# The step semaphore of a three-layer graph kernel, raised on a drain instruction instead of on the last matmul

## The chip, the cores and the metric

The kernel runs on one core of a Trainium2 chip. The core has five engines with instruction streams of their own: TensorE (matmul; the profile calls it PE, and its weight loads PEld), VectorE (DVE), ScalarE (ACT), GpSimd (POOL) and SyncE (SP), which issues transfers. They meet through semaphores. The metric is the time of one execution on the device in microseconds (us). TensorE's clock has two levels, 2.4 and 1.2 GHz; the profile gives the granted clock as 1.00 and 0.50.

## The reference, cut to what matters

There are 6250 nodes with 256 features, 100000 edges sorted by destination, 32 attributes for an edge, and three relations.

```python
ew = edge_attr @ edge_w + edge_b
inv_cnt = [1.0 / jnp.maximum(jax.ops.segment_sum(m, dst, num_segments=n), 1.0) for m in rel_masks]
for l in range(3):
    residual = x
    msg = jax.nn.relu(x[src] * ew)
    out = jnp.zeros((n, D), dtype=x.dtype)
    for i in range(3):
        h = jax.ops.segment_sum(msg * rel_masks[i][:, None], dst, num_segments=n)
        h = h * inv_cnt[i][:, None]
        out = out + h @ weights[l, i]
    out = out + x @ roots[l] + biases[l]
    x = residual + jax.nn.relu(out)
return _layernorm(x_in + x)
```

## The kernel before

**Tiles and steps.** The edges are cut into 782 tiles of 128, and two tiles make a step, so a layer has 391 steps (`NP`); the nodes are cut into 49 blocks of 128 (`NB`). All engines run the same hand-written order: for each layer `l` and each step `q` every engine does its part, and a few parts run ahead or behind by a fixed number of steps. The chain for a pair of tiles is: GpSimd gathers the source rows of each tile into the ring `xg` of 12 tiles (L635); TensorE multiplies the edges' attributes by the edge weights (`edge_weights`, four matmuls, L811); VectorE multiplies the gathered rows by them (L1119); ScalarE applies the relu (L715); TensorE collects the messages into sums of nodes with a selector matrix `S` (`collect`, eight matmuls, L830); VectorE adds these sums into the accumulator `acc` (L1001, twice).

**TensorE's step.** In step `q` TensorE does `edge_weights` for pair `q + 1`, then, in the steps where they are due, `mix` for a block (four matmuls, L879, in four steps of a block), `turn_x` (transposes of a block, L854), and in layer 0 also `count` (L842) and `attr_turn` (four transposes of attributes, L784), and last `collect` for pair `q - 1`. In layer 0 `collect` begins with two small bf16 matmuls that count edges (L825). Each of these parts begins with waits of its own: `edge_weights` for VectorE's multiply of two pairs before (`s_m`) and for the attributes, `collect` for ScalarE's relu (`s_r`) and for VectorE's adds and selectors, `attr_turn` and `turn_x` for copies that ScalarE makes of what TensorE turned before (`s_xc`, `s_atc`). The profile numbers layers from 1 in what follows: layer 1 is `l == 0`.

**The step semaphore.** At the end of every step in which TensorE has work, the last matmul of the step raises `s_step` by one. All others count steps with it: VectorE's multiply waits for the step that weighed its pair (`weighed`), VectorE's add for the step that collected it (`collected`), VectorE's block operations for a mix (`mixed`), ScalarE's copies for a turning, SyncE's loads of attributes for a step that has used the buffer, and GpSimd's gather for the step that collected the pair which had its place in the ring:

```python
def gather(l, j):
    n = l * NT + j
    if n >= XR:
        eng.wait_ge(s_step, collected((n - XR) // 2))
```

Between layers GpSimd waits until the new node rows are stored. TensorE waits for no step of its own. A step's length is thus set by whichever of the engines or transfers is last, and the ring lets gathers run up to six steps ahead of `collect`.

Of the kernel before, what the change touches and what calls it, by code (L numbers as in the profile page):

```python
# [59 lines left out]
def gnn_program(nc, x_in, src, dst, edge_attr, edge_type, weights, roots, biases, edge_w, edge_b, due, out):  # L60
# [34 lines left out]
    def rows(k):  # L95

        return 128 if blocks[k] < NB - 1 else NLAST

    def tiles_of(g):
        return 4 if g < NG - 1 else NT - 4 * (NG - 1)  # L100

    def ring(l, i, depth, per):

        n = l * per + i
        return n % depth, n // depth + 1

    ctx = ExitStack()
    with ctx:
# [3 lines left out]
        def sem(name):  # L112
            return ctx.enter_context(nc.semaphore(name))
# [73 lines left out]
        s_step, s_m, s_r, s_S, s_acc = (sem(n) for n in ("s_step", "s_m", "s_r", "s_S", "s_acc"))  # L187
# [23 lines left out]
        def uses(l, i, depth, per):  # L211

            return len(range(i, l * per, depth))
# [5 lines left out]
        def starting(q, lag):  # L219

            return [k for k in range(NB) if starts[k] + lag == q]
# [6 lines left out]
        def turn_step(k):  # L228

            return starts[k] - (2 if k < NB - 2 else 4)  # L230

        def mix_step(l, k, m):

            if k == NB - 2:
                return starts[k] + (-1, 0, 1, 1)[m]
            if m == 0 and k == NB - 1:
                return turn_step(k) + 2
            return starts[k] + (2 * m if wide(l, k) else 1 + m)

        def products(k, m):  # L240

            b = pD[m // 2] if k < NB - 1 else pE[m // 2]
            return b[0:rows(k), 256 * (m % 2):256 * (m % 2) + 256]

        def acc_by(k):

            return min(NT, 2 * (starts[k] - 2))

        def slot(l, j):

            return 4 * ((l * NQ + j // 4) % (SR // 4)) + j % 4
# [3 lines left out]
        def tensor_works(l, q):  # L255

            return (0 <= q + 1 < NP or 0 <= q - 1 < NP or (l == 0 and (bool(starting(q, 1)) or q % 2 and 1 <= (q + 3) // 2 < NG))
                    or any(q == turn_step(k) for k in range(NB))
                    or any(q == mix_step(l, k, m) for k in range(NB) for m in range(R + 1)))
# [491 lines left out]
        def _(eng):  # L751
# [27 lines left out]
            def attr_turn(g):  # L779
                eng.wait_ge(s_lo, g + 1)  # L780
                eng.wait_ge(s_atc, g)
                eng.wait_ge(s_xc, turned[0])
                for i in range(tiles_of(g)):
                    last = eng.transpose(pT[0:64, 128 * i:128 * i + 128], hs[:, g % 3, i, :], ident[:, :])  # L784
                return last
# [8 lines left out]
            def edge_weights(l, q):  # L794
                Q = l * NP + q
                g = q // 2
                sl, times = ring(l, g, TR, NG)
                if q % 2 == 0:
                    if l == 0:
                        eng.wait_ge(s_atc, g + 1)  # L800
                    else:
                        eng.wait_ge(s_at[sl], 16 * (times - uses(1, sl, TR, NG)))
                if Q >= 2:
                    eng.wait_ge(s_m, Q - 1)
                if l and q == 0:
                    eng.wait_ge(s_f0, NB * l)
                    eng.wait_ge(s_f1, NB * l)
                for i in range(2):
                    c = 256 * (q % 2) + 128 * i
                    for p in range(2):  # L810
                        last = eng.matmul(pE[Q % 2][:, 256 * i:256 * i + 256], at[:, sl, c:c + 128],  # L811
                                          wsb[:, p, :], start=(p == 0), stop=(p == 1))
                return last

            def collect(l, q):
                V = l * NP + q
                eng.wait_ge(s_r, V + 1)
                if V >= 2:
                    eng.wait_ge(s_acc, 2 * (V - 1))
                eng.wait_ge(s_S, q // 2 + 1 + l * NQ)  # L820
                if l == 0:
                    eng.wait_ge(s_ob, q // 2 + 1)
                    eng.wait_ge(s_oh, 2 * V + 2)
                    for i in range(2):
                        eng.matmul(pA[V % 2][:, 384:384 + HW], oh_a[:, (2 * V + i) % AR, :],  # L825
                                   oh_b[:, slot(l, 2 * q + i), :], start=(i == 0), stop=(i == 1))
                for i in range(2):
                    n = 2 * V + i
                    for h in range(2):
                        last = eng.matmul(pA[V % 2][:, 192 * i + 96 * h:192 * i + 96 * h + 96],  # L830
                                          xg[:, n % XR, 128 * h:128 * h + 128], S[:, slot(l, 2 * q + i), :],
                                          start=True, stop=True)
                return last

            def count(k):

                if k == 0:
                    eng.wait_ge(s_df, 4)
                else:
                    eng.wait_ge(s_inv, 2 * k - 1)  # L840
                eng.wait_ge(s_cn, min(NP, starts[k] - 1))
                return eng.matmul(pH[:, 4 * (k % 2):4 * (k % 2) + 3], diff[:, :],  # L842
                                  cnt[:, 3 * blocks[k]:3 * blocks[k] + 3], start=True, stop=True)

            def turn_x(l, k):
                K, n = NB * l + k, rows(k)
                eng.wait_ge(s_xl[K % XB], 16 * (K // XB + 1))
                if K:
                    eng.wait_ge(s_xc, K)
                if l == 0:  # L850
                    eng.wait_ge(s_atc, min(NG, turn_step(k) // 2 + 2))
                    turned[0] += 1
                for h in range(2):
                    last = eng.transpose(pT[:, 128 * h:128 * h + n], xblk[0:n, K % XB, 128 * h:128 * h + 128],  # L854
                                         ident[0:n, 0:n])
                return last

            def mix(l, k, m):

                K, n = NB * l + k, rows(k)  # L860
                o = products(k, m)
                if k == NB - 1 and m == 0:
                    eng.wait_ge(s_m, (l + 1) * NP)
                if m == 0:
                    eng.wait_ge(s_xc, K + 1)
                if m == 0 and 0 < k < NB - 1:
                    eng.wait_ge(s_f0, K)
                if m == 0:
                    if k == 0:
                        eng.wait_ge(s_w, 80 * (l + 1))  # L870
                if m == 1:
                    eng.wait_ge(s_acc, l * NT + acc_by(k))
                if m == 2 and 0 < k < NB - 1:
                    eng.wait_ge(s_f1, K)
                for h in range(2):
                    r = m - 1
                    a = (acc[:, h, 384 * blocks[k] + r:384 * blocks[k] + r + 3 * (n - 1) + 1:3] if m
                         else xT[:, K % XT, 128 * h:128 * h + n])
                    last = eng.matmul(o, a, W[:, 2 * (r % 4) + h, :], start=(h == 0), stop=(h == 1))  # L879
                return last  # L880

            def fast():
                for l in range(L):
                    for q in range(-3, end):
                        if 0 <= q + 1 < NP:
                            last = edge_weights(l, q + 1)
                        if l == 0:
                            for k in starting(q, 1):
                                last = count(k)
                        for k in range(NB):  # L890
                            for m in range(R + 1):
                                if q == mix_step(l, k, m):
                                    last = mix(l, k, m)
                        if l == 0 and q % 2 and 1 <= (q + 3) // 2 < NG:
                            last = attr_turn((q + 3) // 2)
                        for k in range(NB):
                            if q == turn_step(k):
                                last = turn_x(l, k)
                        if 0 <= q - 1 < NP:
                            last = collect(l, q - 1)  # L900
                        if tensor_works(l, q):
                            last.then_inc(s_step, 1)

            both(eng, "tensor", fast)


# [265 lines left out]
```

## Time and profile before

| | |
|---|---|
| median of 3 runs | 3130.73 us (3129.75 to 3136.15) |
| the profiled execution | 3129.66 us, span 3127.9 us |
| TensorE busy | 2628.8 us, 84%, 18430 matmuls |
| TensorE weight loads | 2436.6 us, 78% |
| GpSimd busy | 2288.8 us, 73% |
| VectorE busy | 2145.7 us, 69% |
| ScalarE busy | 1266.7 us, 40% |
| mean granted clock | 0.953 |

The span runs from the first to the last instruction of the one profiled execution. Gathers of layer 1 run from 37 to 1061 us, those of layer 2 from 1090 to 2087, those of layer 3 from 2106 to about 3107. Ends of matmuls are modelled by the profile, and matmuls overlap, so a group of eight takes less than eight times one. A timeline row merges consecutive instructions of one line; its bracket is the idle time of the engine ahead of it and what ended it.

### The profile page before, as it was taken

The numbers are of one execution on the slowest core, as the hardware profiler recorded it, in microseconds if no ns is written. First come the engines' busy times: TensorE is split into PE (matmuls) and PEld (weight loads), VectorE is DVE, ScalarE is ACT, GpSimd is POOL, SyncE is SP. The second block draws the span as 40 slices with busy tenths as digits, with TensorE's granted clock in tenths as the row PEclk, the third lists the DMA queues.
The fourth block names the chain that finished last, engine by engine and source line by source line (L and its number), as shares of the span: only waits on it lengthen the run. The fifth ranks groups of instructions, "written<-read, shape, count | busy, mean of one in ns | idle before, by whom it ended". The sixth has DMA issues, their size and how long they took to land. (4 is left out here: it accounts for less than half of the span.)

```text
span 3127.9 us, 59660 instructions
## 1 busy us (share of the span) xinstructions
PE 2628.8 (84%) x18430; PEld 2436.6 (78%) x18430; DVE 2145.7 (69%) x5997; ACT 1266.7 (40%) x2700; POOL 2288.8 (73%) x2368
## 2 busy tenths in 40 slices
PE   6988888888888788888888888877888888888887
PEld 5888888888888677787877777877778787777786
DVE  6777777767677556666666666656666766677676
ACT  6666666656566422223322323322232322223222
POOL 7777777667677477777777777757777777777775
PEclk9999999999999989989999999989998999999999
DMA  5555555555555354544445445445455555555553
GB/s 140 153 152 153 152 155 144 146 143 150 142 152 150 102 147 139 145 138 145 143 142 145 143 141 145 144 120 149 145 148 148 147 148 149 148 150 153 149 152 109
DMA packets 318632, 450.88 MB, mean 144 GB/s; under 512 B 155997, under 2 KB 205803, under 8 KB 318315
## 3 DMA queue, kind: packets, MB, share of 16 engines
q0 software_dynamic: 112608, 307.65, 34.9%
q1 hardware_dynamic: 205706, 139.36, 15.7%
q8 instruction: 156, 2.56, 0.3%
q14 instruction: 162, 1.32, 0.1%
HBM read 401.96 MB, written 44.82 MB: 143 GB/s over the span
## 5 line engine op out<-in xcount | busy, mean ns | idle before, releaser
L635 POOL DMA_INDIRECT xg<-x,idx x1564 | 1517.8, 970 | 525.0 <-issue 417.0
L715 ACT ACTIVATE xg<-xg 128x512 f32<-128x512 f32 x1173 | 740.2, 631 | 1822.2 <-DVE xg L1119 1815.2
L1119 DVE TENSOR_TENSOR xg<-xg,bank 128x512 f32<-128x512 f32 x1173 | 805.1, 686 | 907.4 <-DMA xg<-x,idx 430.7
L830 PE MATMUL bank<-S,xg 128*128 128x96 f32 x9384 | 1329.0, 287 | 93.1 <-DVE acc L1001 75.8
L830 PEld LDWEIGHTS bank<-S,xg 128*128 128x128 f32 x9384 | 1229.9, 201 | 157.5 <-ACT xg L715 114.9
L811 PE MATMUL bank<-wsb,at 128*128 128x256 f32 x4692 | 891.3, 314 | 260.1 <-DVE xg L1119 218.4
L635 POOL DMA_INDIRECT xg<-in_x_dram,idx x782 | 755.8, 966 | 288.9 <-issue 205.5
L811 PEld LDWEIGHTS bank<-wsb,at 128*128 128x128 f32 x4692 | 671.2, 201 | 321.0 <-issue 206.4
L1001 DVE TENSOR_TENSOR acc<-acc,bank 128x192 f32 x2346 | 811.9, 346 | 26.0 <-DVE acc L1001 14.9
L879 PE MATMUL bank<-W,acc 128*128 128x256 f32 x1764 | 479.8, 396 | 4.6 <-DVE acc L1001 2.7
L879 PEld LDWEIGHTS bank<-W,acc 128*128 128x128 f32 x1764 | 379.4, 255 | 7.0 <-DVE acc L1001 3.4
L982 DVE TENSOR_TENSOR S<-iota,kr 128x384 f32<-128x384 bf16 x588 | 327.2, 556 | 0.1
L732 ACT ACTIVATE oh_a<-iota,lo 128x128 bf16<-128x128 bf16 x782 | 265.9, 388 | 0.0
L1018 DVE SCALAR_TENSOR_TENSOR t<-bank,inv,t 128x256 f32<-128x256 f32 x441 | 209.3, 475 | 2.4 <-PE bank L879 2.1
L784 PE MATMUL bank<-ident,hs 128*64 128x128 f32 x782 | 120.5, 277 | 64.8 <-ACT xT L723 64.8
L879 PE MATMUL bank<-W,xT 128*128 128x256 f32 (+1 forms) x588 | 161.8, 400 | 0.5 <-DVE t L1018 0.5
L784 PEld LDWEIGHTS bank<-ident,hs 128*64 128x64 f32 x782 | 82.5, 117 | 74.6 <-DVE hs L920 72.8
L879 PEld LDWEIGHTS bank<-W,xT 128*128 128x128 f32 (+1 forms) x588 | 109.6, 203 | 10.7 <-issue 0.7
L686 ACT ACTIVATE at<-bank 64x512 fp32r<-64x512 f32 x196 | 112.4, 573 | 0.1
L854 PE MATMUL bank<-ident,xblk 128*128 128x128 f32 (+1 forms) x294 | 61.0, 291 | 47.1 <-ACT at L686 47.1
L825 PEld LDWEIGHTS bank<-oh_b,oh_a 128*128 128x128 bf16 x782 | 72.8, 98 | 24.8 <-issue 2.2
L739 ACT ACTIVATE acc<-zcol 128x768 f32<-128x768 f32 (+1 forms) x98 | 81.4, 830 | 16.7 <-PE bank L879 9.0
(87 smaller groups left out, 733.9 us busy)
## 6 DMA issues: line engine op xcount, KB each, us to landing
at<-attr_t SPq DMA_DIRECT2D x390, 128.0 KB
xg<-x,idx POOLq DMA_INDIRECT x1564
attr_t<-at SPq DMA_DIRECT2D x195, 128.0 KB
xg<-in_x_dram,idx POOLq DMA_INDIRECT x782
hs<-in_edge_attr_dram SPq DMA_DIRECT2D x195, 64.0 KB
x<-t SPq DMA_DIRECT2D x96, 128.0 KB
xblk<-x SPq DMA_DIRECT2D x96, 128.0 KB
xblk<-in_x_dram SPq DMA_DIRECT2D x48, 128.0 KB
```

The source lines that it names most:

```text
L635: eng.indirect_dma_start(out=xg[:, n % XR, :], out_offset=None, in_=xs[l], in_offset=bass.IndirectOffsetOnAxis(ap=idx[:, tile(j):tile(j) + ...
L686: eng.activation(at[0:64, g % TR, 0:w], pT[0:64, 0:w], ACT.Copy).then_inc(s_atc, 1)
L715: eng.activation(v, v, ACT.Relu).then_inc(s_r, 1)
L732: eng.activation(oh_a[:, j % AR, :], iota[:, 1:129], ACT.Sign, bias=lo[:, tile(j):tile(j) + 1]).then_inc(s_oh, 1)
L784: last = eng.transpose(pT[0:64, 128 * i:128 * i + 128], hs[:, g % 3, i, :], ident[:, :])
L811: last = eng.matmul(pE[Q % 2][:, 256 * i:256 * i + 256], at[:, sl, c:c + 128], wsb[:, p, :], start=(p == 0), stop=(p == 1))
L830: last = eng.matmul(pA[V % 2][:, 192 * i + 96 * h:192 * i + 96 * h + 96], xg[:, n % XR, 128 * h:128 * h + 128], S[:, slot(l, 2 * q + i), : ...
L879: last = eng.matmul(o, a, W[:, 2 * (r % 4) + h, :], start=(h == 0), stop=(h == 1))
L982: eng.tensor_tensor(S[:, at4:at4 + w, :], iota[:, 1:WK + 1].unsqueeze(1).to_broadcast([128, w, WK]), kr[:, c:c + w].unsqueeze(2).to_broadc ...
L1001: eng.tensor_tensor(a, a, pA[V % 2][:, 192 * i:192 * i + 192] .rearrange("p (h w) -> p h w", h=2), ALU.add).then_inc(s_acc, 1)
L1018: return eng.scalar_tensor_tensor(tt, products(k, m), inv[0:n, 3 * blocks[k] + r:3 * blocks[k] + r + 1], tt, ALU.mult, ALU.add)
L1119: eng.tensor_tensor(v, v, pE[Q % 2][:, :].rearrange("p (i d) -> p i d", i=2), ALU.mult).then_inc(s_m, 1)
```

## The change

The step semaphore is no longer raised by the last matmul of a step. A drain instruction on TensorE's queue stands behind it, and this one raises the semaphore. The functions that build the parts return their last instruction as before; it is not used any more in the loop.

```diff
                 for l in range(L):
                     for q in range(-3, end):
                         if 0 <= q + 1 < NP:
-                            last = edge_weights(l, q + 1)
+                            edge_weights(l, q + 1)
...
-                                    last = mix(l, k, m)
+                                    mix(l, k, m)
...
                         if 0 <= q - 1 < NP:
-                            last = collect(l, q - 1)
+                            collect(l, q - 1)
                         if tensor_works(l, q):
-                            last.then_inc(s_step, 1)
+                            eng.drain().then_inc(s_step, 1)
```

## Rows read from the trace of the kernel before

**Rows 1.** The page: the span, and busy time by engine.

```profile
span 3127.9 us, 59660 instructions
PE 2628.8 (84%) x18430; PEld 2436.6 (78%) x18430; DVE 2145.7 (69%) x5997; ACT 1266.7 (40%) x2700; POOL 2288.8 (73%) x2368
```

**Rows 2.** Windows of the three layers: length, busy time and count by engine, clock, DMA.

```profile
core 0: us, PE busy (x) PEld busy (x) DVE busy (x) ACT busy (x) POOL busy (x), PEclk, DMA share, GB/s
37.00:1061.00 1024.00, 890.17 (x7066) 831.02 (x7066) 743.82 (x2437) 640.16 (x1630) 742.28 (x770) 0.99 0.56 149
1090.00:2087.00 997.00, 844.32 (x5522) 779.41 (x5523) 654.61 (x1592) 292.35 (x483) 757.58 (x782) 0.94 0.49 143
2106.00:3107.00 1001.00, 837.32 (x5537) 777.90 (x5537) 688.75 (x1823) 291.24 (x530) 759.90 (x782) 0.94 0.51 149
```

**Rows 3.** The page's groups: busy us, mean ns of one, idle before.

```profile
L635 POOL DMA_INDIRECT xg<-x,idx x1564 | 1517.8, 970 | 525.0 <-issue 417.0
...
L811 PE MATMUL bank<-wsb,at 128*128 128x256 f32 x4692 | 891.3, 314 | 260.1 <-DVE xg L1119 218.4
```

**Rows 4.** GpSimd's waits in layer 2: us in total, times, longest us.

```profile
POOL xg L635 <- issue: 207.9, 682, 0.3
POOL xg L635 <- PE bank L830: 30.2, 99, 0.3
```

**Rows 5.** Waits of all engines in layer 1 (37 to 1061 us).

```profile
DVE xg L1119 <- PE bank L830: 231.2, 200, 3.3
...
POOL xg L635 <- PE bank L830: 79.8, 108, 2.2
...
PE bank L784 <- ACT xT L723: 64.3, 47, 1.4
...
PE bank L854 <- ACT at L686: 45.8, 47, 2.0
...
PEld bank L811 <- ACT at L686: 21.2, 37, 1.0
...
PEld bank L811 <- issue: 10.7, 23, 0.9
```

**Rows 6.** Timeline of layer 1 from 500 us.

```profile
502.17 1.11 PE L830 MATMUL bank<-S,xg 128*128 128x96 f32 x8
...
503.06 0.72 PE L811 MATMUL bank<-wsb,at 128*128 128x256 f32 x4
...
503.41 0.69 DVE L1119 TENSOR_TENSOR xg<-xg,bank 128x512 f32<-128x512 f32 x1 [0.52 <-PE bank L830]
```

**Rows 7.** Lines L830 and L1159 (start of the program): durations in ns, min/median/max.

```profile
L830 PE MATMUL bank<-S,xg x9384: 243/275/508, 33.1 to 3111.7; 128*128 128x96 f32 x200
...
L1159 PEldq DRAIN  x1: 8/8/8, 0.3 to 0.3; - x1
L1159 POOLq DRAIN  x1: 187/187/187, 0.4 to 0.4; - x1
```

**Rows 8.** Timelines of layer 2 from 1499 us and of layer 3 from 3091 us.

```profile
1499.76 0.72 PE L811 MATMUL bank<-wsb,at 128*128 128x256 f32 x4
...
1500.31 1.03 PE L830 MATMUL bank<-S,xg 128*128 128x96 f32 x8
...
1501.12 0.72 PE L811 MATMUL bank<-wsb,at 128*128 128x256 f32 x4
...
1506.33 1.20 PE L811 MATMUL bank<-wsb,at 128*128 128x256 f32 x4
...
1507.33 1.86 PE L830 MATMUL bank<-S,xg 128*128 128x96 f32 x8
...
3091.16 0.69 DVE L1119 TENSOR_TENSOR xg<-xg,bank 128x512 f32<-128x512 f32 x1 [1.15 <-DMA xg<-x,idx]
...
3091.97 0.54 PEld L811 LDWEIGHTS bank<-wsb,at 128*128 128x128 f32 x4 [0.92 <-issue]
```

**Rows 9.** Groups of TensorE in layer 1 (37 to 1061 us).

```profile
L811 PE MATMUL bank<-wsb,at 128*128 128x256 f32 x1536 | 281.6, 306 | 22.1 <-ACT at L686 15.2 <-issue 6.9
```

**Rows 10.** Waits of TensorE's weight loads in layer 2 (1090 to 2087 us).

```profile
PEld bank L811 <- issue: 76.5, 88, 4.0
...
PEld bank L811 <- DVE xg L1119: 54.0, 68, 3.1
PEld bank L811 <- DMA at<-attr_t: 7.5, 1, 7.5
```

**Rows 11.** Waits in layer 3 (2106 to 3107 us).

```profile
DVE xg L1119 <- DMA xg<-x,idx: 235.3, 179, 11.4
...
PEld bank L811 <- issue: 119.2, 116, 4.8
...
PEld bank L811 <- DVE xg L1119: 15.9, 30, 1.2
```

**Rows 12.** Windows around one stretch of low clock, columns as in rows 2.

```profile
1502.70:1506.10 3.40, 1.72 (x13) 1.41 (x13) 2.96 (x8) 0.88 (x2) 2.49 (x4) 1.00 0.52 149
1506.10:1509.50 3.40, 3.40 (x18) 3.40 (x18) 2.29 (x6) 1.01 (x2) 2.59 (x3) 0.50 0.60 170
1509.50:1512.90 3.40, 2.87 (x24) 2.59 (x24) 1.31 (x3) 0.63 (x1) 2.69 (x3) 1.00 0.57 163
```

More of the change, by code:

```diff
@@ L885, in fast @@
                         if 0 <= q + 1 < NP:
-                            last = edge_weights(l, q + 1)
+                            edge_weights(l, q + 1)
                         if l == 0:
                             for k in starting(q, 1):
-                                last = count(k)
+                                count(k)
                         for k in range(NB):
@@ L892, in fast @@
                                 if q == mix_step(l, k, m):
-                                    last = mix(l, k, m)
+                                    mix(l, k, m)
                         if l == 0 and q % 2 and 1 <= (q + 3) // 2 < NG:
-                            last = attr_turn((q + 3) // 2)
+                            attr_turn((q + 3) // 2)
                         for k in range(NB):
                             if q == turn_step(k):
-                                last = turn_x(l, k)
+                                turn_x(l, k)
                         if 0 <= q - 1 < NP:
-                            last = collect(l, q - 1)
+                            collect(l, q - 1)
                         if tensor_works(l, q):
-                            last.then_inc(s_step, 1)
+                            eng.drain().then_inc(s_step, 1)
             both(eng, "tensor", fast)
```

## The prediction

> **What bounds the kernel now.** I read the page first: TensorE is busy 84% of the span, GpSimd 73%, VectorE 69% [rows 1]. The share alone would name TensorE. The windows of the three layers say more [rows 2]. In layers 2 and 3 GpSimd issues 782 gathers in 997 and 1001 us. One gather takes 0.97 us [rows 3], and about 0.30 us of "issue" follows it: 207.9 us over 682 waits, while its waits for TensorE are 99 of 0.3 us each, no longer than an issue gap [rows 4]. So 757.6 us busy and 782 x 0.302 = 236 us between them make 994 of 997 us: in layers 2 and 3 the rhythm is GpSimd's, 2.54 us for the two gathers of a step, and TensorE (844 of 997 us busy, 85%) follows it.
>
> Layer 1 is different. Its 770 gathers would need 742.3 + 770 x 0.302 = 975 us, and it takes 1024 [rows 2]. The waits of GpSimd show why: TensorE holds it 108 times for 79.8 us, up to 2.2 us [rows 5]; 47 us of these lie above the 0.30 us that stands there anyway. TensorE is busy 890 of 1024 us there, and its idle 134 us is nearly all forced: 64.3 us before the turning of edge attributes (47 times, waiting for ScalarE) and 45.8 us before the turning of a block (47 times) [rows 5]. VectorE waits in layer 1 for TensorE, 231 us, and hardly for a gather. So in layer 1 whatever TensorE loses is lost by all.
>
> **What the change removes and adds.** The increment leaves the last matmul, and a drain carries it. No operand, buffer or count moves; every waiter of the step semaphore (VectorE's multiply, add and selectors, ScalarE's copies, GpSimd's gathers, SyncE's reloads) waits for the same step as before. The moment of the release changes little: today it follows the last matmul's completion, and the drain also ends when that matmul completes. VectorE today starts 0.13 us after the modelled end of a step's last matmul (502.17 + 1.11 = 503.28, start at 503.41) [rows 6]; the drain can add a few tens of ns.
>
> What it costs lies behind it: TensorE's next instruction. Behind the drain are queued the four attribute products of the next step (L811), its mixes and turnings, and its collect. Today these run straight on: the eight collect products of a step end by the model at 503.28, and the next step's first product started at 503.06, 0.22 us earlier [rows 6]. One L830 matmul lasts 0.275 us in the median [rows 7], but eight take 1.11 us, so one follows the other by (1.11 - 0.275) / 7 = 0.12 us: matmuls overlap, and the drain takes the overlap away once a step.
>
> **The price of one drain.** It is not in the trace as a drain behind matmuls, so I bound it. Below: TensorE restarts at the modelled end itself, 0.22 us. Above: completion as late as the 0.13 us after which VectorE has already started; then a restart, 0.12 us, which is what passes between the end of VectorE's multiply (3091.16 + 0.69 = 3091.85) and the first weight load that waited for it (3091.97) [rows 8]; then the drain itself, at most the 0.19 us that GpSimd's drain behind its first fills took [rows 7]. That is 0.22 + 0.13 + 0.12 + 0.19 = 0.66 us. TensorE's own drain at the start of the program, with nothing in flight, took 8 ns [rows 7], and it is the engine in question; so I take it as nearly free and completion in the middle, 0.05 us: 0.22 + 0.05 + 0.12 = 0.39 us a step. Where TensorE is idle ahead of L811 anyway, for longer than this, the drain costs nothing.
>
> The Trainium skill, PSUM — Partial Sum Buffer, section "Engine vs sequencer instructions", says that a drain waits for the engine to go fully idle; no row here shows one behind matmuls. Another rule of the Trainium skill gives a smaller bubble. TensorE: Matmul & The Clock Gate, section "Single matmul latency", puts a single warm matmul at (398 + N) / 2.4 ns against a gap of N / 2.4 + 2.5 in a stream, so about 0.16 us is what a lone one cannot hide. The rows say at least 0.22. By the page's 0.16, carried through the terms below, the whole would be an estimated +70 us and 3200 us, by the rows +170.
>
> **The sum, layer by layer.** Layer 1 has 1536 / 4 = 384 steps [rows 9]. TensorE's weight load sat idle ahead of L811 in 37 + 23 = 60 of them [rows 5], so 324 run straight on: 324 x 0.39 = 126 us. Part comes back: the 94 forced waits for ScalarE (64.3 and 45.8 us) run from the end of an earlier step, which the drain hardly moves, while TensorE arrives 0.39 us later, so each is shorter by that: 94 x 0.39 = 37 us. Net +90 us, all on the path.
>
> Layer 2 has 391 steps, with idle ahead of L811 in 88 + 68 + 1 = 157 [rows 10]: 234 x 0.39 = 91 us of new bubbles. Layer 3: idle in 116 + 30 = 146 of 391 [rows 11]: 245 x 0.39 = 96 us. Here there is cover: TensorE is idle 997 - 844 = 153 and 1001 - 837 = 164 us, mostly for gathers that land late (VectorE waits up to 11.4 us for one [rows 11]). With the bubbles TensorE would have 935 of 997 and 933 of 1001 us to do, 94 and 93%. If late gathers were spread evenly, GpSimd would keep its rhythm and nothing would show. They come in bursts, and after one TensorE has to catch up: today a step without a mix needs 0.55 + 0.81 = 1.36 us at full clock (1501.12 less 1499.76 [rows 8]) against a rhythm of 2.54; mixes bring the mean to 844 / 391 = 2.16. With 0.39 on top it is 2.55, no faster than the gathers come. The bounds are 0 (all absorbed) and 91 + 96 = 187 us (nothing). I take two fifths, as 94% is nearer to a saturated engine than to a free one, but every late gather still hides bubbles: 36 + 38 = 74 us. When the cover is gone, what comes late next is GpSimd: the ring of 12 tiles is full, and a gather waits for the step that frees its tile.
>
> The remaining 15 or so steps (start, between layers, end) give 15 x 0.39 = 6 us. Sum: 90 + 74 + 6 = +170 us. The profiled execution took 3129.66 us (its span is 3127.9), and the median shown is 3130.73, 1 us more, so both give **3300 us**.
>
> **Rivals.**
> The drain is nearly free (chance 0.06). For it: 8 ns for TensorE's own. The Trainium skill, VectorE: DVE Perf Modes, section "The DRAIN you can't avoid", calls short drains of about 12 ns boilerplate on every engine. By rows: of 4692 / 4 = 1173 steps with edge products [rows 3] and some 15 without, 324 + 234 + 245 + 15 = 818 run straight on; at 8 ns they give 7 us, 3137 us. Against it: that row had nothing in flight, and the drain has to outlast 0.22 us of overlap here.
>
> Layers 2 and 3 absorb everything (0.15): only layer 1 and the ends pay, 96 us, 3226 us. For it: 153 us of idle. Against it: the bursts.
>
> The clock stays low for longer (0.18). TensorE falls to half clock (0.50, 1.2 GHz) in stretches of some us and comes back at once while it is solidly busy: 3.40 of 3.40 us busy at 0.50 from 1506.1, at 1.00 before and afterwards [rows 12]. A drain puts holes even into a saturated stretch. If low stretches last three times as long, layers 2 and 3, at a mean clock of 0.94 or about 12% of the time low [rows 2], would be low in 36%. At half clock L811 takes 1.20 us for 0.72 and L830 1.86 for 1.03 to 1.11 [rows 6, 8], so about 0.4 of a low us is lost: 0.24 x 1998 x 0.4 = 190 us more, 3490 us. Against it: the same late gathers hurt less once TensorE lags behind.
>
> Faster (0.03), by one mechanism: the sequencer's increment reaches VectorE and ScalarE sooner than the matmul's. The place would be the 94 forced waits of layer 1; at most the 0.13 us could be gained on each, 12 us, 3118 us. It decides only if TensorE restarts within 0.03 us of where it does now, since 324 x 0.04 us already uses the 12 us up. The 0.22 us of overlap speak against it.
>
> **How the numbers follow.** My forecast has 0.58. With a bubble of 0.22 us the sum is 51 + 42 + 3 = 96 us, 3226 us; with 0.66 us it is 152 + 126 + 10 = 288, 3418 us (layers 2 and 3 at two fifths), and 152 + 316 + 10 = 478, 3608 us, if they absorb nothing. The absorbing rival is at 3226 and the clock's at 3490. A range of 3195 to 3440 leaves out the free drain and the gain below (0.09, with a very short bubble) and most of the clock's case above. Within 0.2%, some 6 us, is what a measurement here cannot tell from no change: slower 0.92, same 0.05 (most of the free drain's case), faster 0.03.
>
> **What would show it.** Right: some 1173 + 15 drains on TensorE's sequencer, each lasting until the last matmul is through; weight loads of L811 idle ahead in nearly every step rather than 60 of 384 in layer 1; TensorE's busy time about the same, near 2630 us, in a longer span; GpSimd waiting for TensorE in layers 2 and 3 with waits well over 0.3 us; VectorE waiting less for gathers there. Layer 1 should grow from 1024 to about 1114 us, layers 2 and 3 from about 1000 to about 1035 each. Wrong: L811 starting within 0.1 us of the modelled end of L830; VectorE's start after L830 moved by more than 0.1 us; a mean clock well under 0.94 in layers 2 and 3, or under 0.95 in layer 1, which would make the clock the cause.

## The result

The changed kernel takes 3219.25 us in the median of 8 runs (3212.06 to 3230.98), the kernel before 3130.24 (3127.23 to 3136.15): 89 us more, a ratio of 1.0291 with a 95% interval of 1.0271 to 1.0311. I had forecast 3300 us in a range of 3195 to 3440. The direction holds; the size that I forecast is nearly twice what came. The profiled execution took 3226.82 us, with a span of 3225.1.

The page of the changed kernel, first its span and its busy times:

```profile
span 3225.1 us, 60849 instructions
PE 2787.5 (86%) x18430; PEld 2500.9 (78%) x18430; DVE 2147.4 (67%) x5997; ACT 1267.6 (39%) x2700; POOL 2267.3 (70%) x2368
```

There are 60849 - 59660 = 1189 more instructions than before [rows 1]: the drains. Their row, and that of the wait instruction at L804, which is spoken of below (durations in ns, min/median/max):

```profile
L902 PEldq DRAIN  x1189: 358/1762/4417, 26.7 to 3212.6; - x199
L804 PEldq EVENT_SEMAPHORE  x585: 51/51/51, 29.8 to 3199.0; - x195
```

Next, the windows of its three layers (length, busy time and count by engine, clock, DMA share, GB/s):

```profile
37.00:1163.40 1126.40, 991.66 (x7069) 880.42 (x7068) 746.37 (x2435) 640.40 (x1626) 730.91 (x770) 0.95 0.52 135
1194.00:2185.00 991.00, 863.07 (x5498) 780.84 (x5499) 650.29 (x1586) 291.45 (x482) 752.60 (x782) 0.93 0.50 144
2208.00:3199.50 991.50, 866.91 (x5515) 785.54 (x5516) 686.08 (x1815) 290.01 (x528) 753.33 (x782) 0.93 0.51 150
```

Against [rows 2] layer 1 grew by 102 us, and layers 2 and 3 are 6 and 10 us shorter. These two differences say no more than that nothing was lost: over all the profiles of kernels with at most one drain a step, layers 2 and 3 took between 989.5 and 1003.5 us. The whole loss is layer 1's. The timeline of the changed kernel there shows two step boundaries, one of each kind:

```profile
503.81 1.11 PE L830 MATMUL bank<-S,xg 128*128 128x96 f32 x8
505.07 0.69 DVE L1119 TENSOR_TENSOR xg<-xg,bank 128x512 f32<-128x512 f32 x1 [1.62 <-PEq L902]
505.12 0.54 PEld L811 LDWEIGHTS bank<-wsb,at 128*128 128x128 f32 x4 [0.37 <-issue]
505.15 0.71 PE L811 MATMUL bank<-wsb,at 128*128 128x256 f32 x4 [0.23 <-issue]
...
506.34 1.11 PE L830 MATMUL bank<-S,xg 128*128 128x96 f32 x8
...
507.52 0.54 PEld L811 LDWEIGHTS bank<-wsb,at 128*128 128x128 f32 x4 [0.24 <-issue]
507.53 0.74 PE L811 MATMUL bank<-wsb,at 128*128 128x256 f32 x4
```

The collect products end by the model at 504.92 and 507.45, and the next step's first product starts at 505.15 and 507.53, 0.23 and 0.08 us later; before it started 0.22 us earlier [rows 6]. So the bubble is 0.45 us on one kind of boundary and 0.30 on the other, 0.38 in the mean. The two are typical: over all 384 steps of layer 1 in the trace, the first product starts 0.08 us after the modelled end in 192, 0.23 in 185, and later in the other 7. The longer kind leads into steps in which edge_weights waits on a second semaphore, with a wait instruction of its own (the row of L804 above). That this instruction makes the 0.15 us, and that the queue of matmuls hid it before, is read from the coincidence; no run took it out alone. VectorE's multiply starts at 505.07, 0.15 us after the modelled end, against 0.13 before: the release itself hardly moved.

The waits of layer 1 after the change, and GpSimd's in layer 2 (us in total, times, longest):

```profile
POOL xg L635 <- PEq L902: 246.0, 283, 2.7
...
PEld bank L811 <- issue: 97.6, 326, 0.5
...
PE bank L784 <- ACT xT L723: 41.9, 47, 1.0
...
PE bank L854 <- ACT at L686: 30.5, 47, 1.3
PEld bank L811 <- ACT at L686: 22.4, 58, 0.7
```

```profile
POOL xg L635 <- issue: 202.2, 664, 0.3
POOL xg L635 <- PEq L902: 35.8, 117, 0.5
```

In layer 1 the waits of GpSimd for TensorE went from 79.8 [rows 5] to 246 us, and L902 is the drain. In layer 2 they are still no longer than an issue gap, but for one or two. So the drain opens the same gaps in every layer (0.08 and 0.23 us behind the modelled end in layers 2 and 3 as well), and only one layer becomes longer by them.

### The profile page after: what moved, and what is told of

Same layout as the page of the kernel before. It is cut to its first block and busy times, and to the rows that moved or that the text cites. A ratio compares the mean times of both kernels' runs of the same rounds, so it can differ in the third digit from the quotient of the medians.

```text
span 3225.1 us, 60849 instructions
## 1 busy us (share of the span) xinstructions
PE 2787.5 (86%) x18430; PEld 2500.9 (78%) x18430; DVE 2147.4 (67%) x5997; ACT 1267.6 (39%) x2700; POOL 2267.3 (70%) x2368
## 5 line engine op out<-in xcount | busy, mean ns | idle before, releaser
L830 PE MATMUL bank<-S,xg 128*128 128x96 f32 x9384 | 1324.0, 287 | 28.2 <-DVE acc L1001 20.0
L830 PEld LDWEIGHTS bank<-S,xg 128*128 128x128 f32 x9384 | 1244.2, 202 | 61.0 <-ACT xg L715 31.4
L811 PE MATMUL bank<-wsb,at 128*128 128x256 f32 x4692 | 896.0, 315 | 302.3 <-DVE xg L1119 123.4
L811 PEld LDWEIGHTS bank<-wsb,at 128*128 128x128 f32 x4692 | 665.2, 199 | 483.2 <-issue 387.0
L635 POOL DMA_INDIRECT xg<-in_x_dram,idx x782 | 745.1, 953 | 402.6 <-PEq L902 246.0
L879 PE MATMUL bank<-W,xT 128*128 128x256 f32 (+1 forms) x588 | 177.3, 430 | 0.5 <-DVE t L1018 0.5
L784 PE MATMUL bank<-ident,hs 128*64 128x128 f32 x782 | 123.6, 283 | 42.0 <-ACT xT L723 41.9
L879 PEld LDWEIGHTS bank<-W,xT 128*128 128x128 f32 (+1 forms) x588 | 118.3, 219 | 13.0 <-issue 0.7
L784 PEld LDWEIGHTS bank<-ident,hs 128*64 128x64 f32 x782 | 84.1, 119 | 52.9 <-DVE hs L920 51.0
L1086 DVE TENSOR_TENSOR cnt<-cnt,bank 128x12 f32<-128x12 f32 x391 | 60.7, 155 | 53.0 <-PEq L902 53.0
```

The source lines that it names most:

```text
L635: eng.indirect_dma_start(out=xg[:, n % XR, :], out_offset=None, in_=xs[l], in_offset=bass.IndirectOffsetOnAxis(ap=idx[:, tile(j):tile(j) + ...
```

## The experiments

Theory A: the only cost is TensorE's restart behind the drain; it is paid where TensorE sets the pace (layer 1) and taken in by TensorE's idle time where GpSimd does (layers 2 and 3).

**1 and 2. The change in one part of the layers only.**

```diff
-                            eng.drain().then_inc(s_step, 1)
+                            (last if l else eng.drain()).then_inc(s_step, 1)    # drains in layer 1
+                            (eng.drain() if l else last).then_inc(s_step, 1)    # drains in layers 2 and 3
```

> Drains at the steps of layer 1 only, increments on the last matmul in layers 2 and 3. Theory A (the bubble behind each drain, about 0.38 us, is paid in layer 1, where TensorE sets the pace, and is covered by TensorE's idle time in layers 2 and 3): 85 to 105 us slower than before, the whole effect of the change (+89 by the medians); layer 1 near 1127 us, layers 2 and 3 as before. Rival B (layers 2 and 3 pay too, and their pace in the one profile is chance): 55 to 75 us slower, so that 20 us or more are left for the other half.

> Drains at the steps of layers 2 and 3 only. Theory A: within 8 us of before (3122 to 3138), TensorE's idle time ahead of the edge products takes in all 479 bubbles, GpSimd's waits for TensorE stay at 0.3 us. Rival B: 15 to 40 us slower.

Drains in layer 1 alone: 3225.06 us against 3132.38 for the kernel before on the same chip, ratio 1.0300 (1.0277 to 1.0324). Drains in layers 2 and 3 alone: 3129.5 us, ratio 0.999 (0.9978 to 1.0003). The first has the whole effect, the second none, as theory A had it. Layer 1 of the first run's profile:

```profile
37.00:1150.80 1113.80, 977.72 (x7073) 869.32 (x7072) 746.51 (x2435) 640.99 (x1628) 731.07 (x769) 0.97 0.52 136
```

**3. Release or restart.** The increment back on the matmul, a drain without one behind it.

```diff
-                            eng.drain().then_inc(s_step, 1)
+                            last.then_inc(s_step, 1)
+                            eng.drain()
```

> The increment is back on the last matmul of every step, and a drain without an increment stands behind it: TensorE is held up as in the changed kernel, the release is that of the kernel before. Theory A (all of the loss is TensorE's restart): 3210 to 3230 us, as the changed kernel. Rival C (the later release of the waiting engines, some 0.02 us a step in the traces, is multiplied by the loop between the engines): 3195 us or less.

3219.63 us, ratio 1.0283 (1.0256 to 1.0311), the changed kernel's time. The move of the increment has no cost that this run can tell; the drain behind it makes the loss.

**4. What a drain costs by itself.**

```diff
+                            eng.drain()
                             eng.drain().then_inc(s_step, 1)
```

> Two drains behind every step, the increment on the second. Theory A (a drain costs the overlap that it takes away and next to nothing itself, so the second, on an empty engine, costs 0.01 to 0.06 us in each of 384 steps of layer 1): 3222 to 3245 us. Rival D (the drain has a fixed cost of its own of 0.15 us or more, which the first one pays as well): 3275 us or more.

3264.11 us, ratio 1.0408 (1.0381 to 1.0436): above what theory A allowed and below the rival. The second drain (line L903) with the engine empty, and a step boundary of layer 1:

```profile
L903 PEldq DRAIN  x1189: 13/13/141, 29.2 to 3257.4; - x199
```

```profile
503.63 1.11 PE L830 MATMUL bank<-S,xg 128*128 128x96 f32 x8
505.04 0.71 PE L811 MATMUL bank<-wsb,at 128*128 128x256 f32 x4 [0.30 <-issue]
```

The row says 13 ns, but L811 now starts 0.30 us after the modelled end (504.74 to 505.04) where one drain made it 0.23, so a second drain costs 0.07 us with what lies between two sequencer instructions. 384 x 0.07 = 27 us of the 45 us over run 3 are that. In the profiles of the two runs layer 1 took 1150 and 1113 us, 37 us more: 30 us of it are idle time of TensorE and 7 us busy time, at a clock of 0.96 for 0.97. If the first drain costs as an instruction what the second does, which was not measured, some 0.07 of its 0.38 us are that, and the rest is the overlap and the restart.

**5 and 6. How much layers 2 and 3 can take.** A drain more ahead of collect, in every step of layers 2 and 3, then in every second one.

```diff
                         if 0 <= q - 1 < NP:
+                            if l:                # half the dose: if l and q % 2:
+                                eng.drain()
                             collect(l, q - 1)
```

> The changed kernel with one more drain, without an increment, ahead of collect in every step of layers 2 and 3. In the profile after TensorE is busy 864 and 867 of 991 us there, idle some 128 and 124. A second bubble of 0.3 to 0.45 us in 391 steps is 120 to 175 us a layer, more than is left. Theory A (layers 2 and 3 absorb because TensorE has idle time left, and only as much as is left): 3280 to 3370 us, GpSimd's waits for TensorE in these layers well over 0.3 us, TensorE idle for late gathers hardly at all. Rival F (GpSimd's rhythm covers more than TensorE's idle time shows, as the bubbles are not on any path there): under 3240 us.

> The changed kernel with the additional drain ahead of collect in every second step of layers 2 and 3, half the dose of the run with it in every step, which cost 61 us in each of these layers. About 195 x 0.4 = 80 us of bubbles a layer against 124 to 128 us of idle time. Theory A (TensorE's idle time takes in what fits, and the loss begins only where it ends): layers 2 and 3 within 15 us each of the changed kernel's 991, 3210 to 3245 us. Rival I (the loss grows in proportion from the first bubble on, as my prediction had it with two fifths): 25 to 35 us a layer, 3270 to 3290 us.

Every step: 3349.11 us, ratio 1.0720 (1.0664 to 1.0776), inside theory A's range. Every second: 3251.8 us against 3138.52 on the same chip, ratio 1.0374 (1.0347 to 1.0401), 7 us above theory A's range and 18 below the proportional rival's. The kernel before was slower on this chip, though (3138.52 us): against it the half dose costs 113 us, 24 more than the changed kernel's 89. Windows of layers 2 and 3, first of the full dose, then of the half:

```profile
1177.00:2229.00 1052.00, 911.12 (x5472) 751.91 (x5472) 651.25 (x1581) 290.35 (x480) 745.02 (x782) 0.97 0.47 135
2259.00:3312.00 1053.00, 910.33 (x5472) 751.15 (x5472) 687.07 (x1807) 288.46 (x525) 747.69 (x782) 0.97 0.49 141
```

```profile
1190.00:2188.20 998.20, 874.54 (x5497) 756.87 (x5497) 649.39 (x1585) 291.35 (x482) 754.88 (x782) 0.96 0.49 143
2212.50:3216.00 1003.50, 881.61 (x5500) 763.78 (x5501) 684.04 (x1813) 289.46 (x527) 754.67 (x782) 0.95 0.51 148
```

One bubble a step costs a layer nothing, one and a half cost 7 and 12 us over the changed kernel, two cost 61 us in each. The 7 and 12 by themselves are hardly outside what layers differ by from profile to profile; with the 24 us of the medians behind them they are a small loss. That is a cover with an end, not a share: half of the extra dose does not cost half of 61. VectorE's waits in layer 3 of the full dose show the cover used up; of 179 waits for a gather [rows 11] one is left:

```profile
DVE xg L1121 <- PEq L904: 353.3, 338, 2.9
DVE xg L1121 <- DMA xg<-x,idx: 11.4, 1, 11.4
```

**7 and 8. Take away layer 1's forced waits.** TensorE's collect ahead of the two turnings in a step, without the drain and with it.

```diff
+                        if 0 <= q - 1 < NP:
+                            last = collect(l, q - 1)
                         if l == 0 and q % 2 and 1 <= (q + 3) // 2 < NG:
                             last = attr_turn((q + 3) // 2)
                         for k in range(NB):
                             if q == turn_step(k):
                                 last = turn_x(l, k)
-                        if 0 <= q - 1 < NP:
-                            last = collect(l, q - 1)
```

> The kernel before with TensorE's collect ahead of attr_turn and turn_x in the step, no drain. It takes the 110 us of waits for ScalarE in layer 1 behind the 1.1 us of collect. Theory A (layer 1 is TensorE's, and these waits are on its path; GpSimd's 975 us is the floor of the layer): 25 to 47 us faster, 3085 to 3107 us, GpSimd's waits over 0.3 us gone. Rival G (the waits only move to collect, or layer 1 is bound by the loop over VectorE and ScalarE): within 10 us of before.

> The same order with the drain of the changed kernel. Theory A: the waits that are left there (41.9 and 30.5 us in layer 1) go as well, but the bubbles stay on TensorE's path: 45 to 75 us faster than the changed kernel, 3145 to 3175 us, and 40 us or more slower than the same order without the drain. Rival H (the drain's loss comes through these forced waits and the low clock behind them): within 25 us of the same order without the drain.

Without the drain: 3072.4 us against 3129.62, ratio 0.983 (0.9781 to 0.9879), 57 us faster and better than both kernels. With it: 3119.72 us, ratio 0.9964 (0.9946 to 0.9982), 47 us slower than without. Layer 1 of the two, in this order:

```profile
37.00:1010.50 973.50, 883.05 (x7083) 826.53 (x7084) 745.50 (x2441) 642.08 (x1632) 739.18 (x769) 0.99 0.58 156
```

```profile
37.00:1049.60 1012.60, 947.04 (x7069) 828.14 (x7069) 747.48 (x2435) 640.55 (x1625) 733.90 (x769) 0.99 0.57 150
```

Layer 1 without the drain is at GpSimd's rhythm, 973.5 us where the prediction put it at 975. With the drain it is 1012.6, so TensorE is again the bound and pays 39 us; the same edit cost 102 in the old order, some of it by the clock. Both runs gained more than I expected: the first by 10 us, the second by 25. In the changed kernel the new order took 114 us from layer 1, and only 41.9 + 30.5 - 3.6 = 69 us of that are forced waits; what is left of these is this row of the run with drain:

```profile
PE bank L854 <- ACT at L686: 3.6, 12, 0.3
```

The other 45 us are TensorE's busy time, 991.66 us in the changed kernel and 947.04 now for the same 7069 matmuls, and the clock of the window went from 0.95 to 0.99 with it. By the trace TensorE was at half clock for 104 us of layer 1 there and for 13 us here; at 0.4 us lost in each us at half clock, the prediction's figure, the 91 us less are an estimated 36 us. The rest was not taken apart.

These two runs also give the price of the drain with the clock out of it, since both are at 0.99: TensorE is busy for 64 us more (883.05 and 947.04) because neighbours that overlapped now follow one another, its idle time shrinks from 90 to 66 us, and the layer is 39 us longer.

**9. Half a dose in layer 1.** Drains at the odd steps of layer 1 only.

```diff
-                            last.then_inc(s_step, 1)
+                            (eng.drain() if l == 0 and q % 2 else last).then_inc(s_step, 1)
```

> Drains only in layer 1 and only at its odd steps; they stand ahead of steps whose first product has no wait instruction of its own, where the profile after shows 0.35 us from the last matmul's start to the next weight load, for 0.03 before. Theory A: 0.84 x 192 bubbles of 0.32 us are 52 us, 47 x 0.32 = 15 come back, the clock adds 0 to 15: 35 to 52 us slower than before. Rival E (the loss is mostly the clock's, which answers only to the full dose): under 25 us slower.

3175.28 us, ratio 1.0125 (1.007 to 1.0181), 46 us slower: theory A's range, and half of the full dose. TensorE's waits in its layer 1:

```profile
PE bank L784 <- ACT xT L723: 63.8, 47, 1.4
PE bank L854 <- ACT at L686: 31.8, 47, 1.6
```

L784 stands in odd steps, which now have no drain ahead, and its wait is as before (64.3 [rows 5]). L854 stands in even ones, and its wait fell by 14.0 us, 0.30 for each of the 47: the drain's bubble comes back exactly where a wait follows it.

**10 and 11. Is the ring the cover?** A ring of 10 tiles instead of 12, without and with the drain.

```diff
-    XR, SR, TR, AR = 12, 8, 3, 6
+    XR, SR, TR, AR = 10, 8, 3, 6
```

> The kernel before with a ring of 10 gathered tiles instead of 12: gathers run one step less ahead. It is the pair to the next run. Theory A: layers 2 and 3 hold their pace within 15 us each, layer 1 may lose some 10 to 30 us since its forced waits reach GpSimd sooner: 3135 to 3170 us.

> The changed kernel with the ring of 10 tiles. Theory A (the slack of the ring is not what covers the bubbles in layers 2 and 3, TensorE's idle time is): the drain costs with 10 tiles what it costs with 12, 75 to 105 us over the kernel of the run before, nearly all in layer 1. Rival J (the depth of the ring is the cover, by letting late gathers and the slower step even out): layers 2 and 3 lose 20 us or more each by the drain, 130 us or more in all.

3140.58 us (ratio 1.0014, 0.9995 to 1.0034) and 3235.89 us (ratio 1.0326, 1.0297 to 1.0354): the drain costs 95 us here too. Layers 2 and 3 took 1000.5 and 998 us without it and 1000 and 997 with it. One step less of slack did not let the bubbles through; how short the ring may become before it does was not tried, so whether a deep ring is needed for the cover stays open.

## Why the prediction was right in direction and too high

**What bounds each layer: right.** Layer 1 is TensorE's and layers 2 and 3 are GpSimd's. Runs 1 and 2 split the effect along this line, and run 7 brought layer 1 down to the floor worked out for it.

**The price of one drain: right.** 0.39 us was forecast, 0.38 measured. Of the parts, the overlap of 0.22 us is as I read it. Behind the modelled end I had put one figure, 0.17 us; it is 0.08 or 0.23, the larger where a wait instruction comes first, and 0.16 in the mean. A drain on an empty engine costs 0.07 us rather than nothing. On the Trainium skill's figures (TensorE: Matmul & The Clock Gate, sections "Single matmul latency" and "Back-to-back issue gap") I had estimated 0.16 us; the trace shows 0.38 us, more than twice that, since the overlap that ends is only the first part of the bubble. That a drain waits for the engine to go idle (the Trainium skill, PSUM — Partial Sum Buffer, section "Engine vs sequencer instructions") agrees with the trace: L811 starts after L830's modelled end at every boundary shown, and the rows of the drains last from 0.36 to 4.42 us where the engine has work, against 13 ns for the second of two.

**Layer 1: the wait and the overlap right, the sum right partly by luck.** Forecast: 126 us of bubbles, 37 back from the forced waits, +90. The forced waits gave back 64.3 - 41.9 + 45.8 - 30.5 = 37.7 us. The bubbles came to 109 us in the trace: summed over the 384 steps, the first products started 47 us ahead of the modelled ends before them and start 62 us behind them now. The 126 us were too many because 316 steps ran straight on and not 324, and because the steps that had idle time ahead gave some of it back, which I had not counted. Bubbles and waits alone make +71 us. The layer grew by 90 us in the profile of run 1 and by 102 in that of the changed kernel, and what fills the difference is a term that I had put at nothing here: the low clock, which I had in a rival and in layers 2 and 3 only. TensorE was at half clock for 27 us of layer 1 before, for 65 in run 1 and for 104 in the changed kernel (0.99, 0.97 and 0.95 in the mean). At 0.4 us lost in each, the additional 38 and 77 us are an estimated 15 and 31 us. With them the sums are 87 us for run 1, whose forced waits gave back 36.4 us, and 102 for the changed kernel. So the +90 agrees because bubbles that were put too high stood in for the clock. Run 8 shows that the clock's part can be had back; why the drain lowers the clock in this order of work and not in run 8's was not tested.

**The step that failed** is the one that lets two fifths of the bubbles of layers 2 and 3 through, in the prediction's words "I take two fifths, as 94% is nearer to a saturated engine than to a free one". This term was +74 us; it measured nothing: -6 and -10 us in the profile, within what these layers differ by anyway, and -3 us in run 2, with an interval of -7 to +1. Without it the sum is 3226 us, which I had as a rival at 0.15; the median is 3219. The step before it was sound: TensorE's busy time and the bubbles were to fill 935 and 933 us of these layers, and they fill about 863 + 61 and 867 + 61 (391 steps with 0.16 us behind the modelled end; the lost overlap is in the busy time). Only the conclusion that a layer filled to 94% passes part of its bubbles on was wrong. I had reasoned that bursts of late gathers leave TensorE with work to catch up that the bubbles would make late. The waits of layer 3 after the change show what happened instead:

```profile
DVE xg L1119 <- DMA xg<-x,idx: 155.6, 121, 11.2
PEld bank L811 <- issue: 150.8, 363, 4.2
DVE xg L1119 <- PEq L902: 123.7, 144, 3.3
```

VectorE's waits for late gathers fell from 235.3 [rows 11] to 155.6 us, and TensorE, a little behind, is waited for instead. A late gather now often meets a TensorE that still has work, and the idle time it used to cause there is what the bubbles have filled. GpSimd, whose rhythm ends the layer, noticed neither. By the program the ring lets TensorE be behind by several steps; that this slack is what the cover needs is not shown, as run 11 took one step of it away without effect. Runs 5 and 6 put the end of the cover near one and a half bubbles a step. With 0.16 us behind each drain at the end of a step and 0.19 ahead of collect behind the additional one, TensorE's work and bubbles come to an estimated 973 of 998 us in layer 2 at the half dose and to 1046 of 1052 at the full one, where the layer is TensorE's.

**The rivals.** The nearly free drain is out: it gave 7 us where 89 came. So is the faster release (run 3, and 0.15 us against 0.13). The clock's rival had the place wrong: layers 2 and 3 stayed at 0.93 for 0.94 before, and layer 1, for which it had no term, fell from 0.99 to 0.95 (see run 8, and the last section).

**The signs.** 1189 drains, L811's weight loads idle ahead in all 384 steps of layer 1 (326 + 58), and VectorE waiting less for gathers came as named. Layer 1 took 1114 us in run 1 as named, but 1126 in the changed kernel; layers 2 and 3 took 991 and not 1035. GpSimd's waits well over 0.3 us in layers 2 and 3 did not come. TensorE's busy time rose from 2628.8 to 2787.5 us instead of staying, since time in which two matmuls overlapped had counted once, and since more of layer 1 was at half clock. Two signs of being wrong were touched. At half of the boundaries L811 starts 0.08 us behind the modelled end, within the 0.1 us that I had named; the sign was badly chosen, since the 0.22 us of overlap is lost there too. And layer 1's clock came down to the 0.95 that I had named as the clock's own sign, which fits the part that it has in the loss.

## What to carry to other kernels

Price an instruction that stops an engine's queue by three things: the overlap that it ends, the restart, and the wait instructions behind it that the queue used to hide. Then ask in each stage who sets the rhythm: if another engine does, with a buffer between the two, the stage may take in the bubbles whole until the idle time of the stopped engine is used up. Here one bubble a step cost such a layer nothing and two cost 61 us, and a percentage of them was the wrong estimate. Then look at the clock of the stage before and after: it can hold a part of the loss that no wait shows. Where the engine itself sets the pace, look in its order for waits that other work of the same step could cover: here that gave 57 us, and the edit under study cost 89.

## What the runs showed of the hardware

A drain on TensorE behind finished work shows 13 ns in its row and costs 0.07 us in the stream. The bubble behind a drain is 0.30 us, and 0.45 where a satisfied wait instruction (51 ns in its row) follows; 0.22 us of either is overlap with the next matmul that is lost.

With two drains a step the low clock held on after the change of layers, and then did not come back. Windows of run 5, layer 2, columns as above:

```profile
1200.00:1240.00 40.00, 36.11 (x136) 30.63 (x137) 17.28 (x40) 6.94 (x11) 23.05 (x25) 0.50 0.43 128
1240.00:1260.00 20.00, 18.11 (x87) 14.88 (x86) 9.04 (x23) 4.05 (x7) 10.90 (x12) 0.74 0.32 92
1260.00:1300.00 40.00, 34.35 (x216) 28.24 (x214) 25.02 (x61) 11.46 (x19) 28.36 (x30) 1.00 0.49 139
1251.00:2229.00 978.00, 846.47 (x5232) 697.62 (x5230) 622.41 (x1515) 277.47 (x459) 699.22 (x734) 1.00 0.48 136
```

TensorE was busy for 36.11 of 40 us at half clock and was granted the full one from about 1250, while in the kernel before a stretch of 3.40 us at half clock, all of it busy, was followed by the full one [rows 12]. The same matmuls pack less tightly there, and GpSimd issued 25 gathers in 40 us instead of 30. The kernel before was low behind the same change of layers too, but for less long:

```profile
1090.00:1107.00 17.00, 11.44 (x60) 10.83 (x60) 6.41 (x14) 3.15 (x5) 12.72 (x13) 0.61 0.48 139
1107.00:1124.00 17.00, 11.74 (x68) 10.88 (x68) 8.97 (x22) 3.79 (x6) 12.76 (x14) 0.79 0.66 197
1124.00:1141.00 17.00, 14.66 (x100) 13.26 (x99) 10.78 (x26) 4.69 (x8) 13.02 (x14) 0.91 0.47 135
```

From 1251 us on, the full dose shows no low stretch in layer 2 at all, where the kernel before has some two dozen short ones and the changed kernel over a dozen. Its mean clock in layers 2 and 3, 0.97, is therefore above the 0.94 of the kernel before, so the 61 us that it loses in each are not the clock's. A second drain a step thus went with less time at half clock in layers 2 and 3, while the first one went with more of it in layer 1; what decides between the two is not shown.
